# A routed mixture of experts: fixed regions of 1,024 slots per expert, routing in three batches, one load per block

### What is the reference?

```python
x = _layernorm(x + self_attention(x))            # 16 heads, |i - j| <= 32
x = _layernorm(x + cross_attention(x, ctx_1024)) # 16 heads, 77 keys
probs = softmax(x_flat @ gate_w)                 # 1024 tokens, 8 experts
expert_idx = argmax(probs); expert_w = probs[expert_idx]
for e in range(8):
    h = gelu(x_flat @ w1[e] + b1[e])             # 128 -> 512
    y = h @ w2[e] + b2[e]                        # 512 -> 128
    out = out + where(expert_idx == e, expert_w, 0)[:, None] * y
x = _layernorm(x + out)
```

### What was edited?

Each expert gets a fixed region of 1,024 slots in DRAM, so a token's slot depends only on its expert and on the tokens ahead of it. The 8 tiles are routed and scattered in three batches: tiles 0 to 3 and 4 to 5 inside the last steps of the attention pipeline, tiles 6 and 7 after it. A table on one partition, worked out after the last batch's slots, gives each block's expert and first row. The experts' numbers are packed, 8 to a register, and taken apart by shifts where they are used; SyncE reads a first row into a register for each block and loads that block alone. Each block is transposed on TensorE just ahead of the up projection of the block before it, and ScalarE copies it out between the GELUs of the blocks. All 9,088 slots are filled with padding beforehand, in nine transfers during cross-attention, and w2 is loaded in four parts.

```diff
+CAPACITY = B * S
+SLOTS = E * CAPACITY + (E - 1) * P
+PACK = 8
 class Chain:
...
+        BATCHES = ((0, 4), (4, 6), (6, 8))
...
+        def expert(packed, j):
+            return (packed[j // PACK] // E ** (j % PACK)) % E
...
+            def load_w2(first, after):
+                sp.wait_ge(s_av_ps, after)
+                sp.dma_start(w2_all[:, first:first + 2], t["L0_ffn_w2"][first:first + 2].rearrange("e (c p) d -> p e c d", p=P)).then_inc(s_w2_all, 16)
+            load_w2(0, 4)
+            load_w2(2, 6)
+            spread_values(cross, 0, range(J))
+            load_w2(4, 11)
+            load_w2(6, 13)
+            spread_values(cross, 1, range(J))
...
-            sp.dma_start(slots.rearrange("(j p) r -> p j r", p=P), pad[:].unsqueeze(1).broadcast_to([P, NB, RW])).then_inc(s_prefilled, 16)
-            sp.dma_start(w2_all[:], t["L0_ffn_w2"].rearrange("e (c p) d -> p e c d", p=P)).then_inc(s_w2_all, 16)
-            for half in range(2):
-                spread_values(cross, half, range(J))
+            parts = slots.rearrange("(p n) r -> p (n r)", p=P)
+            pads = pad[:].rearrange("p a r -> p (a r)")
+            for first in range(0, SLOTS // P, PACK):
+                end = min(first + PACK, SLOTS // P)
+                sp.wait_ge(s_av_ps, UNITS + 2 + first // PACK)
+                sp.dma_start(parts[:, first * RW:end * RW], pads[:, 0:(end - first) * RW]).then_inc(s_prefilled, 16)
             sp.wait_ge(s_av_ps, 2 * UNITS)
             sp.dma_start(w1_all, t["L0_ffn_w1"].rearrange("e d f -> d e f")).then_inc(s_w1_all, 16)
-            sp.wait_ge(s_sorted, 16 * B)
-            by_block = slots.rearrange("(j p) r -> p j r", p=P)
-            for s_load, (first, end) in zip(s_xin, LOADS):
-                sp.dma_start(xin[:, first:end, :], by_block[:, first:end, :]).then_inc(s_load, 16)
+            sp.wait_ge(s_first_row, 1)
+            for s_batch, (first, end) in zip(s_sorted, BATCHES):
+                sp.wait_ge(s_batch, 16 * (end - first))
+            for j in range(NB):
+                row = sp.value_load(first_row[0:1, j:j + 1], min_val=0, max_val=SLOTS - P)
+                sp.dma_start(xin[:, j, :], slots[bass.ds(row, P), :]).then_inc(s_xin[j], 16)
...
+            def sort_tiles(i):
+                first, end = BATCHES[i]
+                if i == 0:
+                    pool.wait_ge(s_prefilled, 16 * -(-(SLOTS // P) // PACK))
+                    pool.wait_ge(s_token, 1)
+                pool.wait_ge(s_slot_of, i + 1)
+                pool.wait_ge(s_gate, i + 1)
+                pool.wait_ge(s_normed, NCH + end // CH)
+                for b in range(first, end):
+                    g.indirect_dma_start(slots[:, :], bass.IndirectOffsetOnAxis(ap=slot_of[:, b:b + 1], axis=0), x2_rows[:, b, :], None).then_inc(s_sorted[i], 16)
             for n in range(PAIRS):
                 power(n)
                 if n >= 1 and n <= NCH:
                     queries_pair(n - 1)
                 if n < NCH:
                     residual_pair(n)
-            pool.wait_ge(s_prefilled, 16)
-            pool.wait_ge(s_slot_of, 1)
-            pool.wait_ge(s_gate, 1)
-            pool.wait_ge(s_token, 1)
-            pool.wait_ge(s_normed, PAIRS)
-            for b in range(B):
-                g.indirect_dma_start(slots[:, :], bass.IndirectOffsetOnAxis(ap=slot_of[:, b:b + 1], axis=0), x2_rows[:, b, :], None).then_inc(s_sorted, 16)
+                if n == PAIRS - 2:
+                    sort_tiles(0)
+            sort_tiles(1)
+            sort_tiles(2)
...
+            def places(i):
+                first, end = BATCHES[i]
+                flat = lambda f, e: chosen[:, f:e, :].rearrange("p b e -> p (b e)")
+                pe.wait_ge(s_chosen, i + 2)
+                if i == 0:
+                    pe.wait_ge(s_sort, 6)
+                    pe.wait_ge(s_prob, 2 * UNITS - 1)
+                more = 1 if end == B else 0
+                for back in range(1, end + more):
+                    last = mm(bank(PLACE)[:, first * E:(end + more) * E], ones_bf[:], flat(B + first - back, B + end + more - back),
+                              start=back == 1, stop=back == end + more - 1)
+                    if back == 1:
+                        mm(bank(PLACE)[:, first * E:end * E], before[:], flat(B + first, B + end), start=False, stop=False)
+                last.then_inc(s_place_ps, 1)
...
+                if m == 2 * UNITS - 1:
+                    places(0)
+                if m == 2 * UNITS + 2:
+                    places(1)
+            filler(SPARE, 2)
+            places(2)
+            filler(SPARE, 6)
+            def features_of_block(j):
+                pe.wait_ge(s_xin[j], 16)
+                if j >= 2:
+                    pe.wait_ge(s_xin_t, j - 1)
+                tr(bank(6 + j % 2)[:, 0:P], xin[:, j, 0:D], ident[:]).then_inc(s_xin_t_ps, 1)
...
+                pe.wait_ge(s_xin_t, j + 1)
...
-                e = experts[j]
+                e = expert(packed, j)
...
-            pe.wait_ge(s_w2_all, 16)
-            pe.wait_ge(s_expert_of, 1)
-            experts = [pe.value_load(expert_of[0:1, j:j + 1], min_val=0, max_val=E - 1) for j in range(NB)]
-            keep_clock(2, 8)
-            features_of_blocks(0)
-            pe.wait_ge(s_xin_t[0], 1)
+            pe.wait_ge(s_w2_all, 16 * 4)
+            pe.wait_ge(s_packs, 1)
+            packed = [pe.value_load(packs[0:1, i:i + 1], min_val=0, max_val=E ** PACK - 1) for i in range(2)]
+            filler(SPARE, 6)
+            pe.wait_ge(s_sorted[-1], 16 * CH)
+            filler(SPARE, 6)
+            features_of_block(0)
+            features_of_block(1)
             up(0, 0)
-            for q in range(1, len(QUADS)):
-                features_of_blocks(q)
             for j in range(1, NB):
+                if j + 1 < NB:
+                    features_of_block(j + 1)
                 up(j, j % 2)
-                if j == 1:
-                    for q in range(1, len(QUADS)):
-                        pe.wait_ge(s_xin_t[q], 1)
                 down(j - 1, (j - 1) % 2, first=j <= 2)
             down(NB - 1, 0)
...
+            def exps_of_shifts(i):
+                tiles = slice(*BATCHES[i])
+                act.wait_ge(s_shifted, i + 1)
+                nc.scalar.activation(exps[:, tiles, :], shifted[:, tiles, :], ACT.Exp).then_inc(s_exps, 1)
...
+                if m == 2 * UNITS - 2:
+                    exps_of_shifts(0)
+                if m == 2 * UNITS + 1:
+                    exps_of_shifts(1)
+            exps_of_shifts(2)
...
+            def block_features(j):
+                act.wait_ge(s_xin_t_ps, j + 1)
+                copy(xin_t[:, j, :], bank(6 + j % 2)[:, 0:P]).then_inc(s_xin_t, 1)
...
-            hidden(0, 0)
-            act.wait_ge(s_xin_t_ps, 3)
-            quad_to_sb(copy, 2)
-            for j in (1, 2):
+            block_features(0)
+            block_features(1)
+            for j in range(NB):
                 hidden(j, j % 2)
-            with act.Fori(1, NB // 2) as p:
-                hidden(2 * p + 1, 1)
-                hidden(2 * p + 2, 0)
+                if j + 2 < NB:
+                    block_features(j + 2)
...
+            def choose(i):
+                tiles = slice(*BATCHES[i])
+                n = BATCHES[i][1] - BATCHES[i][0]
+                per_token = lambda a: a[:, tiles].unsqueeze(2).broadcast_to([P, n, E])
+                logits = bank(FEAT)[:, 2 * S:2 * S + B * E].rearrange("p (b e) -> p b e", e=E)[:, tiles, :]
+                dve.wait_ge(s_logits_ps, BATCHES[i][1] // CH)
+                v.tensor_reduce(top[:, tiles], logits, AX.X, ALU.max).then_inc(s_top, 1)
+                dve.wait_ge(s_top, i + 1)
+                v.tensor_tensor(shifted[:, tiles, :], logits, per_token(top), ALU.subtract).then_inc(s_shifted, 1)
+                dve.wait_ge(s_shifted, i + 1)
+                if i == 0:
+                    dve.wait_ge(s_rank, 1)
+                v.scalar_tensor_tensor(ranked[:, tiles, :], shifted[:, tiles, :], 0.0, rank[:].unsqueeze(1).broadcast_to([P, n, E]),
+                                       ALU.is_equal, ALU.mult).then_inc(s_ranked, 1)
+                dve.wait_ge(s_ranked, i + 1)
+                v.tensor_reduce(top_rank[:, tiles], ranked[:, tiles, :], AX.X, ALU.max).then_inc(s_top_rank, 1)
+                dve.wait_ge(s_top_rank, i + 1)
+                v.tensor_tensor(chosen[:, B + BATCHES[i][0]:B + BATCHES[i][1], :], ranked[:, tiles, :], per_token(top_rank), ALU.is_equal).then_inc(s_chosen, 1)
+            def slots_of(i):
+                tiles = slice(*BATCHES[i])
+                n = BATCHES[i][1] - BATCHES[i][0]
+                dve.wait_ge(s_place_ps, i + 1)
+                if i == 0:
+                    dve.wait_ge(s_sort, 6)
+                v.tensor_tensor(place[:, tiles, :], bank(PLACE)[:, 0:B * E].rearrange("p (b e) -> p b e", e=E)[:, tiles, :],
+                                bases[:].unsqueeze(1).broadcast_to([P, n, E]), ALU.add).then_inc(s_placed, 1)
```

(167 more changed lines are left out.)

15 lines of the change are left out of this document (removed).

### What did one profiled run look like?

The page is one execution under the profiler, slowest core; times in us unless marked ns, Lnnn a source line. Parts: engine busy times, 40 slices in busy tenths (PEclk is TensorE's granted clock), DMA queues, the critical chain, the costliest instruction groups (busy, mean ns, idle before and its releaser), DMA issues. The chain is left out here.

```text
span 177.2 us, 5445 instructions
## 1 busy us (share of the span) xinstructions
PE 145.0 (82%) x2075; PEld 122.5 (69%) x2075; DVE 116.1 (66%) x318; ACT 95.5 (54%) x369; POOL 64.3 (36%) x104
## 2 busy tenths in 40 slices
PE   7999899995899999999999979820086999999800
PEld 7848688884789888778787756400075998999700
DVE  5967597376449969898999852370020589999830
ACT  2256876667249889898988841030001665656400
POOL 8992310003005225070501010107720038888881
PEclk9999999998589999999999999985555899999995
DMA  5833222999610001110000007501127000100000
GB/s 144 170 66 65 53 44 50 256 132 289 174 39 12 4 4 22 38 25 4 0 4 4 4 4 258 215 0 44 46 64 195 0 0 21 31 25 21 29 0 0
DMA packets 17764, 11.32 MB, mean 64 GB/s; under 512 B 8687, under 2 KB 15224, under 8 KB 17739
## 3 DMA queue, kind: packets, MB, share of 16 engines
q1 hardware_dynamic: 16731, 9.59, 22.5%
q0 software_dynamic: 864, 1.19, 2.3%
q10 hardware_dynamic: 144, 0.20, 0.4%
HBM read 7.24 MB, written 2.51 MB: 55 GB/s over the span
## 5 line engine op out<-in xcount | busy, mean ns | idle before, releaser
L513 PE MATMUL ps<-pt,vx 128*64 128x128 f32 (+2 forms) x448 | 34.9, 296 | 2.6 <-DVE pt L867 1.9
L513 PEld LDWEIGHTS ps<-pt,vx 128*64 128x64 f32 x448 | 29.6, 211 | 8.5 <-issue 3.8
L394 POOL TENSOR_TENSOR rstd<-var_eps,neg_half 128x2 f32<-128x2 f32 x8 | 5.6, 703 | 71.6 <-DVE var_eps L890 71.6
L746 ACT ACTIVATE prob<-ps,mx 128x64 f32<-128x64 f32 (+1 forms) x128 | 29.5, 369 | 2.1 <-DVE mx L856 2.1
L746 ACT ACTIVATE prob_x<-ps,mx 128x77 f32<-128x77 f32 x128 | 29.4, 393 | 0.0
L709 ACT ACTIVATE av_all<-ps 128x256 f32<-128x256 f32 (+1 forms) x18 | 7.3, 407 | 34.8 <-PE ps L664 18.9
L810 ACT ACTIVATE pt<-ps,b_cur 128x128 f32<-128x128 f32 x60 | 17.2, 367 | 12.4 <-PE ps L671 12.4
L579 PE MATMUL ps<-ones 128*128 128x128 f32 x34 | 8.0, 431 | 13.6 <-issue 12.5
L671 PE MATMUL ps<-av_all,w_cur 128*128 128x128 f32 x120 | 17.9, 295 | 0.8 <-ACT av_all L709 0.7
L437 POOL DMA_INDIRECT out<-qx x15 | 16.0, 1065 | 3.0 <-issue 3.0
L671 PEld LDWEIGHTS ps<-av_all,w_cur 128*128 128x128 f32 x120 | 15.4, 201 | 2.2 <-ACT av_all L709 1.1
(11 more groups left out here) (149 smaller groups left out, 250.4 us busy)
## 6 DMA issues: line engine op xcount, KB each, us to landing
vx<-in_L_ffn_w SPq DMA_DIRECT2D x1, 2048.0 KB, 9.1
vx<-v_sb SPq DMA_DIRECT2D x44, 32.0 KB, 1.9
slots<-pad SPq DMA_DIRECT2D x1, 975.0 KB, 10.5
qx<-slots SPq DMA_DIRECT2D x1, 520.0 KB, 4.4
x<-in_x SPq DMA_DIRECT2D x2, 256.0 KB, 3.8
b_all<-in_L_ffn_b SPq DMA_DIRECT2D x1, 512.0 KB, 4.4
context<-in_ctx SPq DMA_DIRECT2D x1, 308.0 KB
qx<-slots SPq DMA_DIRECT2D x1, 260.0 KB, 3.0
```

Source lines behind the costliest of these rows:

```text
L513: last = mm(o, vx[:, b, i, :, :, 2 * u + h].rearrange("p j w -> p (j w)"), blocks_of[:, h, first:first + step * (number - 1) + 1:step, :], ...
L746: last = nc.scalar.activation(o, bank(pair(m) + i)[:, at:at + size], ACT.Exp, bias=mx[:, m % 2, i, a:a + 1])
```

### What were the times without the change?

| what | us |
|---|---|
| median of 3 runs | 180.09 |
| lowest to highest | 179.07 to 182.19 |
| time of the profiled execution | 179.63 |
| its span, first to last instruction | 177.2 |
| TensorE busy in the span | 145.0 (82%) |
| VectorE busy | 116.1 (66%) |
| ScalarE busy | 95.5 (54%) |
| GpSimd busy | 64.3 (36%) |

### What was predicted before the run?

It took a chain without overlap, from last layer norm through routing, scatters and load to transposes, as the bound, then experts with TensorE and VectorE busy. 12 - 4 - 2.7, some 5 us gained: 175.0 us, range 169.5 to 180.0.

### Faster or slower?

The kernel now needs 6.6% less time.

| | before | after |
|---|---|---|
| median of 10 runs, us | 179.75 | 168.03 |
| lowest to highest, us | 178.16 to 182.95 | 167.13 to 173.54 |
| span of the profiled execution, us | 177.2 | 165.5 |

The ratio is 0.9345, with a 95% interval of 0.9301 to 0.9389: 11.7 us less, in the medians and in the spans. Runs of one kernel lie some microseconds apart because TensorE's clock falls to 0.50 at other places in some of them, so ratios compare undisturbed runs.

The account below looks back on a forecast made before the run.

Parts of the forecast that it names:

- Moving the padding and splitting w2: Before the experts: the larger prefill was said to fall where DMA is idle; no gain or loss entered the sum.
- a slower pace of the experts: In the experts: a transpose and register arithmetic per block, 1.91 to 2.1 us a block, costing 2.7 us over fourteen steps.
- Six scatters and the smaller routing: Between last layer norm and loads: six of eight scatters gone, 7.7 us, and about four routing operations, 1 us.
- The batches' loss in the attention tail: End of attention: routing the first two batches there delays the last layer norm; 4 us taken off the gain.
- One reason given: GpSimd, end of attention: four early scatters, 5.2 us, stand before the power at 111.45 and hold the last norm about as long.
- the other reason given: VectorE, end of attention: five routing operations, a wait for places and six more push the norm at 104.47 back 3 to 4 us.
- Loading and transposing block by block: Before the first blocks: some 1.5 us of load and quad copying saved, plus 1.67 us of eleven transposes.

### Why the prediction had the side right and the size wrong

It forecast 175.0 us, faster, with 169.5 as the lower end; the kernel took 168.03. The gain was 11.7 us where 5 were forecast. Two steps failed. Moving the padding and splitting w2 were put at nothing and gave 4.4 us; a slower pace of the experts was put at a loss of 2.7 us and cost 0.2. The smaller errors are a tail of attention that lost 1.4 us more than forecast and a first block's path that gained 0.9 us more. Together they are the 6.4 us between the 5.2 to which the forecast's terms add up and the 11.6 of the stretches in the traces.

**The main cause of the gain is three parts of similar size: 4.4 us of attention, 4.3 us of batches, and the remaining 3.0 us, put down to the blocks' path.** They are cut from the spans of three profiles, so they add up to 11.7 by construction; how firm each is stands below.

- *Attention, 4.4 us, was missing from the sum.* The prediction saw only that the larger padding falls where DMA is idle, and did not mention that w2 was split; it did not ask what the old padding and the w2 behind it had cost where they stood. With them the DMA engines were full to 46 us, the transfer of an instruction packet started only at 42.30 us, TensorE stood still for 2.67 us and then worked at a clock of 0.50. With w2 in four parts and nothing else changed, the standstill went and the kernel took 176.33 us, ratio 0.9825. In the changed kernel the gap at the same matmul grows with the packet's lateness: none with the packet at 36.83 us, 0.53 us at 40.54 (padding in wide packets and all of w2 put back on end), and 2.18 us at 43.19, when that padding was written in 520-byte packets again. In all three traces with a gap TensorE goes on 2.7 us after the packet starts. What makes it late is narrow padding and w2 together: w2 whole without early padding, or behind wide padding, cost little or nothing (169.94 and 168.22 us), so w2 in parts, wide padding or later padding would each have done most of it. That the packet holds TensorE's own next instructions is inferred from these times; no row says so.
- *The batches: the exchange came out right partly by luck, the tail did not.* Six scatters and the smaller routing were put at 8.7 us, and the stretch from last norm to loads fell by 8.7. In it the scatters gave the 7.8 us forecast (9.04 us from first to last issue before, 1.26 after), but the routing ahead of them gave 2.0 us instead of 1.0 (6.74 to 4.70 us), and 1.1 us that the sum lacked were lost between the last scatter's issue and the loads (2.30 to 3.41 us), where SyncE now reads the first row.
- *The batches' loss in the attention tail was put at 4 us and measured 5.4.* One reason given was wrong: the early scatters ended at 111.14, before GpSimd's power could start at 112.33, and held nothing. One reason was overlooked: ScalarE takes the first batch's exponentials in order, sat idle 2.13 us for their input, and only then began the last unit's exponentials, on which the last score transpose waited. With that one operation moved, the stretch from variance to norm fell from 6.1 to 4.1 us. Against 1.04 us before, that leaves 3.0 us of delay for the other reason given, VectorE's routing work ahead of the norm, which was put at 3 to 4 us. TensorE, too, stood still for 3.48 us ahead of that transpose's result, and its clock reads 0.50 in 104 to 108 us behind it. A third effect was not foreseen: with the last scatters sooner, TensorE's wait is shorter, and its first block runs 1.65 us faster than with one batch in the two profiles; in the other traces with three batches this path took 7.7 to 9.2 us, against 9.7 with one batch, so the size hangs on where the clock rises. With one batch instead of three the profiled span is 4.3 us longer, and on one chip the time 4.2 us.
- *Loading and transposing block by block, put at 3.2 us.* At like clocks the first block's path is 2.1 to 2.4 us shorter: 12.16 us before against 9.73 with one batch, both at 0.50 for most of it; 10.17 with w2 in parts alone against 8.08 after, both near 1.00 from the first up projection on. The load gave nothing: from the last scatter's landing to the first transpose it took 3.05 us before (130.96 to 134.01) and 2.93 with one batch (124.99 to 127.92), because SyncE spends 1.05 us (124.99 to 126.04) on reading the first row into its register and issuing. What is left as the gain are the eleven transposes and the copies in groups, which no run took out alone. With less routing and a slightly shorter tail this part came to 3.0 us (177.2 less 169.8 in the spans, less the 4.4 of attention). Between w2 in parts alone and one batch it is 0.8 us by the spans (170.6 and 169.8) and 4.6 us by the medians (176.33 and 171.77); the former's runs spread over 5 us, so the finer figure stays open.
- *The experts' pace, put at 2.1 us a block and a loss of 2.7 us, did not change*: 34.06 and 34.23 us. This step failed because it took busy TensorE and VectorE for the bound. The chain of waits after shows GpSimd working through power and store in turn without waiting for another engine, 1.95 us a block, as before (149.24 to 151.19 us):

```profile
143.31 0.57 POOL rstd L506
143.88 0.19 issue
144.07 1.09 POOL out L501
...
145.26 0.57 POOL rstd L506
```

TensorE's timeline after, up projection to up projection of the next block:

```profile
127.79 1.06 PE L749 MATMUL ps<-av_all,w_cur 128*128 128x128 f32 x8
128.68 1.06 PE L762 MATMUL ps<-w_all,pt 128*128 x8
129.58 0.27 PE L742 MATMUL ps<-ident,qx 128*128 128x128 f32 x1
129.69 1.06 PE L749 MATMUL ps<-av_all,w_cur 128*128 128x128 f32 x8
```

That is 1.90 us, against 1.78 before (141.50 to 143.28). The transpose costs TensorE 0.12 us a block, where about 0.15 was estimated, and all of it fits under GpSimd's 1.95. That GpSimd sets the pace is read from the chain; no run made GpSimd faster.

TensorE's clock has two levels in all these rows, 0.50 after it has stood still or nearly so and 1.00 after steady work, 1.2 and 2.4 GHz. The Trainium skill, "TensorE: Matmul & The Clock Gate", Part 1, states the same: the gate knows these two levels and follows how busy the engine has been. The trace agrees: 0.50 in 45 to 50 us behind the standstill, 1.00 without it.

### What carries over to other kernels?

A move of a transfer has two ends: ask what it will collide with where it goes, and what it was colliding with where it stood. A gap of an engine in the middle of a group of like instructions, released by "issue", with DMA full and a late packet of an instruction queue ahead of its end (2.7 us, from the packet's start, in the three traces here), is a sign of the second kind.

An engine that reads 99% busy (TensorE before, 20.89 of 21.00 us) need not be the bound; look for the engine whose chain has no gaps, here GpSimd with the power and the store of one block after another. And work slipped into a pipeline's tail stands in the order of every engine it touches, also of the one that only does its smallest piece.

### What did the runs show of the hardware that was not expected?

- A DMA burst can stop TensorE without any data dependence: 2.67 us before and 2.18 us with the narrow packets put back, each between the same two of 32 matmuls, and each ending 2.7 us after a packet of an instruction queue starts.
- At a full DMA share, packets of 520 bytes moved 298 GB/s in 34 to 35 us but 121 GB/s in 36 to 38, and packets of 4,160 bytes 395 GB/s in 34 to 36. The Trainium skill, "DMA: Bandwidth & Descriptors", Specifications, puts the smallest transfer for line rate at 512 bytes; both figures of the narrow packets belong to a size above that limit, so size alone does not settle the rate here. Why they slowed after some 2 us stays open.
- A load at a register's row costs SyncE 1.08 us each (16.26 us for 15, the reads of the rows between them included), against 0.52 us for a load at a fixed address (1.55 us for 3, before).
